# Relation layer of a four-layer graph network: edges taken in an order by relation that is built on the chip

### Which function is being tuned?

```python
def _L0_gnn_ref(x, edge_index, W1_0, W1_1, b1, W2_0, W2_1, b2): ...   # two Chebyshev convolutions
def _L1_gnn_ref(nodes, W_msg, b_msg, w_ih, w_hh, ...): ...            # messages, GRU gates, layer norm

def _L2_gnn_ref(feat, src, dst, etypes, W_rel, film_rel, h_bias, loop_w):
    hW = jnp.einsum('nd,rdo->rno', feat, W_rel)        # 4 relations, 128 -> 128
    hF = jnp.einsum('nd,rdo->rno', feat, film_rel)     # 4 relations, 128 -> 256
    m = hW[etypes, src]
    fw = hF[etypes, dst]
    gamma, beta = fw[:, :out_feat], fw[:, out_feat:]
    m = jax.nn.relu(gamma * m + beta)
    h = jax.ops.segment_sum(m, dst, num_segments=N)
    return h + h_bias + feat @ loop_w

def _L3_gnn_ref(x, edge_index, W_neigh, b_neigh, W_self, b_self):
    neigh = jax.ops.segment_sum(x[src], dst, num_segments=x.shape[0])
    return (neigh @ W_neigh.T + b_neigh) + (x @ W_self.T + b_self)
```

### What does the change do?

A new stage `Order` in phase a sorts the edges by relation on the chip: it makes masks of the four relations, counts and ranks by matmuls, starts each relation at a full tile, and scatters a record of two row numbers for each edge into a table in DRAM by 100 indirect DMAs. These stand in GpSimd's queue after place 5 of `d0a`. The table comes back at the end of phase b. `Film` then works on 104 tiles (26 blocks) in that order. It gathers source rows and destination rows from one table that holds both kinds, so there is no second gather that mends. It loads the tile's relation into a register of PE and multiplies each tile once, with the weights which that register selects, and scatters the messages by row number. The masks are gone, and so is the self update of the destination rows, which is now made in `d2`, with normalization and transposes. `s3` fetches its rows by a new column instead of a load and a mend. The weaving weights in phase c change (`each`).

```diff
+            if b == 0 and self.window_after is not None:
+                self.window_after(sp)
...
-    DX, DY, DH, D2, G = 13, 5, 2, 4, 2
+    DX, DY, DH, D2, G = 13, 5, 2, 2, 2
...
+class Order(Stage):
...
+        def load(b):
+            sp.wait_ge(self.table.stored, 16)
+            sp.dma_start(self.relation[:, :], self.args["relation_columns"]).then_inc(self.loaded, 16)
+
+        def clear(b):
+            sp.wait_ge(self.link, 2)
+            sp.dma_start(c.order_table.rearrange("(p j) k -> p (j k)", p=P), self.nothing[:, :]).then_inc(self.cleared, 16)
+
+        return [(0, load), (2, clear)]
...
+        def put(b):
+            pool.wait_ge(self.cleared, 16)
+            pool.wait_ge(self.link, 12)
+            for i in range(c.tiles):
+                nc.gpsimd.indirect_dma_start(
+                    out=c.order_table, out_offset=bass.IndirectOffsetOnAxis(ap=self.at[:, i:i + 1], axis=0),
+                    in_=self.record[:, i], in_offset=None, bounds_check=c.order_table.shape[0] - 1,
+                    oob_is_err=False).then_inc(self.placed, 16)
+
+        return [(8, put)]
...
+        def ones(b):
+            dve.wait_ge(self.loaded, 16)
+            for r in range(NREL):
+                last = nc.vector.tensor_scalar(self.is_one[:, r * T:(r + 1) * T], self.relation[:, :], float(r), None, ALU.is_equal)
+            last.then_inc(self.link, 1)
...
+        def placing(b):
+            step(8)
+            for r in range(NREL):
+                part = self.inside[:, r * T:(r + 1) * T]
+                last = nc.vector.scalar_tensor_tensor(part, part, self.first_row[:, r:r + 1], self.is_one[:, r * T:(r + 1) * T], ALU.add, ALU.mult)
+            last.then_inc(self.link, 1)
...
+        def records(b):
+            link = c.at_src[:, :, 1].bitcast(I32)
+            nc.vector.scalar_tensor_tensor(self.parts[:, 0:T], link, float(HALO - c.first_node_row), c.src_row[:, :], ALU.add, ALU.subtract)
+            nc.vector.scalar_tensor_tensor(self.parts[:, T:2 * T], link, float(c.order_tiles * P), self.place[:, :], ALU.add, ALU.subtract)
+            nc.vector.tensor_scalar(self.record[:, :, 1], c.slot_of[:, :], HALO, None, ALU.add).then_inc(self.between, 1)
+            dve.wait_ge(self.between, 8)
+            for k in range(2):
+                part = self.parts[:, k * T:(k + 1) * T]
+                last = nc.vector.scalar_tensor_tensor(part, link, float(c.wide), part, ALU.is_lt, ALU.mult)
+            last.then_inc(self.between, 1)
+            dve.wait_ge(self.between, 9)
+            nc.vector.scalar_tensor_tensor(self.record[:, :, 0], self.parts[:, 0:T], float(c.first_node_row), c.src_row[:, :], ALU.add, ALU.add)
+            nc.vector.tensor_tensor(c.third_at[:, :], self.parts[:, T:2 * T], self.place[:, :], ALU.add).then_inc(self.link, 1)
+
+        return [(1, ones), (3, spread_out), (5, starts), (6, placing), (7, records)]
...
+        def count(b):
+            pe.wait_ge(self.link, 1)
+            for r in range(NREL):
+                last = nc.tensor.matmul(self.bank[0:T, r:r + 1], self.is_one[:, r * T:(r + 1) * T], c.ones[:, 0:1], start=True, stop=True)
+            last.then_inc(self.counted, 1)
+
+        def rank(b):
+            pe.wait_ge(self.link, 4)
+            for r in range(NREL):
+                to, wide = self.bank[:, r * T:(r + 1) * T], self.wide[0:T, r * P:(r + 1) * P]
+                nc.tensor.matmul(to, c.earlier[:, :], self.is_one[:, r * T:(r + 1) * T], start=True, stop=False)
+                nc.tensor.matmul(to, wide, c.earlier[0:T, 0:T], start=False, stop=True)
+                last = nc.tensor.matmul(self.bank[:, NREL * T + r:NREL * T + r + 1], wide, c.ones[0:T, 0:1], start=True, stop=True)
+            last.then_inc(self.ranked, 1)
+
+        def through(b):
+            pe.wait_ge(self.link, 5)
+
+        return [(2, count), (4, rank), (6, through)]
...
-    DX, DD, DR, DN, DH, DY = 7, 6, 3, 2, 2, 2
+    DX, DR, DN, DH, DY = 8, 6, 2, 2, 3
...
-        def load(b):
-            if b >= self.DD:
-                sp.wait_ge(self.y_ready[1], b - self.DD + 1)
-            sp.dma_start(self.xd[:, b % self.DD], slot_rows(self.dests, b, P)).then_inc(self.loaded.of(b), 16)
-
-        def load_rel(b):
-            if b >= self.DR:
-                sp.wait_ge(self.masked[1], b - self.DR + 1)
-            sp.dma_start(self.rel[:, b % self.DR], c.relation_row[:, b * BLK:(b + 1) * BLK].to_broadcast([P, BLK])).then_inc(
-                self.rel_loaded.of(b), 16)
-
-        def store(k, out, b):
-            sp.wait_ge(self.y_ready[k], b + 1)
-            sp.dma_start(slot_rows(out, b, P), self.y[k][:, b % self.DY]).then_inc(self.stored[k].of(b), 16)
-
-        def store_msg(b):
-            sp.wait_ge(self.msg_ready, b + 1)
-            sp.dma_start(slot_rows(c.msg, b, P, HALO), self.msg[:, b % self.DY]).then_inc(self.msg_stored.of(b), 16)
-
-        return [(2, load), (6, load_rel), (12, lambda b: store(0, self.s_out, b)), (13, lambda b: store(1, self.d_out, b)), (14, store_msg)]
+        def store(b):
+            sp.wait_ge(self.y_ready, b + 1)
+            sp.dma_start(slot_rows(self.s_out, b, P), self.y[:, b % self.DY]).then_inc(self.stored.of(b), 16)
+
+        return [(12, store)]
...
         nc, c = self.nc, self.c
 
-        def bring(b):
-            if b >= self.DX:
-                pool.wait_ge(self.y_ready[0], b - self.DX + 1)
+        def bring(k, b):
+            if b >= self.depth[k]:
+                if k == 0:
+                    pool.wait_ge(self.y_ready, b - self.DX + 1)
+                else:
+                    pool.wait_ge(self.norm_ready[1], b - self.DR + 1)
             for t in range(TPB):
-                i = b * TPB + t
                 nc.gpsimd.indirect_dma_start(
-                    out=self.xs[:, b % self.DX, t], out_offset=None, in_=self.table,
-                    in_offset=bass.IndirectOffsetOnAxis(ap=c.src_row[:, i:i + 1], axis=0),
-                    bounds_check=self.table.shape[0] - 1, oob_is_err=False).then_inc(self.brought.of(b), 16)
-
-        def mend(b):
-            self.brought.wait(pool, b)
+                    out=self.x(k, b)[:, t], out_offset=None, in_=self.table,
+                    in_offset=bass.IndirectOffsetOnAxis(ap=c.order[:, b * TPB + t, k:k + 1], axis=0),
+                    bounds_check=self.table.shape[0] - 1, oob_is_err=False).then_inc(self.brought[k].of(b), 16)
+
+        def send(b):
+            pool.wait_ge(self.msg_ready, b + 1)
             for t in range(TPB):
-                i = b * TPB + t
                 nc.gpsimd.indirect_dma_start(
-                    out=self.xs[:, b % self.DX, t], out_offset=None, in_=self.mend,
-                    in_offset=bass.IndirectOffsetOnAxis(ap=c.mend_at(i), axis=0),
-                    bounds_check=self.mend.shape[0] - 1, oob_is_err=False).then_inc(self.mended.of(b), 16)
-
-        return [(2, mend), (0, bring)]
+                    out=c.msg, out_offset=bass.IndirectOffsetOnAxis(ap=c.order[:, b * TPB + t, 1:2], axis=0),
+                    in_=self.msg[:, b % self.DY, t], in_offset=None, bounds_check=c.msg.shape[0] - 1,
+                    oob_is_err=False).then_inc(self.msg_stored.of(b), 16)
+
+        return [(0, lambda b: bring(0, b)), (1, lambda b: bring(1, b)), (14, send)]
...
-        def mask(k, b):
-            dve.wait_ge(self.hT_ready[k], b + 1)
-            if k == 0:
-                self.rel_loaded.wait(dve, b)
-            if b >= 1:
-                dve.wait_ge(self.multiplied[k], b)
-            for q in range(NREL):
-                last = nc.vector.scalar_tensor_tensor(self.hm[k][:, q], self.rel[:, b % self.DR], float(q), self.hT[k][:, b % self.DH],
-                                                      ALU.is_equal, ALU.mult)
-            last.then_inc(self.masked[k], 1)
-
-        def add(k, b):
-            dve.wait_ge(self.updated[k], b + 1)
+        def add(b):
+            dve.wait_ge(self.updated, b + 1)
             if b >= self.DY:
-                self.stored[k].wait(dve, b - self.DY)
-            nc.vector.tensor_tensor(flat(self.y[k][:, b % self.DY]), self.p_u[:, :], flat(self.x(k, b)), ALU.add).then_inc(self.y_ready[k], 1)
+                self.stored.wait(dve, b - self.DY)
+            nc.vector.tensor_tensor(flat(self.y[:, b % self.DY]), self.p_u[:, :], flat(self.x(0, b)), ALU.add).then_inc(self.y_ready, 1)
...
-        def update(k, b):
-            pe.wait_ge(self.hT_ready[k], b + 1)
-            if k == 1:
-                pe.wait_ge(self.y_ready[0], b + 1)
-            elif b >= 1:
-                pe.wait_ge(self.y_ready[1], b)
+        def update(b):
+            pe.wait_ge(self.hT_ready[0], b + 1)
+            if b >= 1:
+                pe.wait_ge(self.y_ready, b)
             nc.tensor.matmul(self.p_u[:, :], c.unit_rows[:, :], c.bias["h_bias"], start=True, stop=False)
             for t in range(TPB):
-                last = nc.tensor.matmul(self.p_u[:, t * P:(t + 1) * P], self.hT[k][:, b % self.DH, t * P:(t + 1) * P],
```

(132 more changed lines are left out.)

88 lines of the change are left out of this document (82 added, 6 removed).

### What did one profiled run look like?

One profiled execution on the slowest core, in us unless ns is written; L12 is line 12 of the kernel. 1 busy time (PEld: TensorE's weight loads), 2 busy tenths in 40 slices (PEclk: granted clock), 3 DMA queues, 4 the chain that ended last, 5 costly groups with the idle time before them and its releaser, 6 DMA issues. The chain is left out here.

```text
span 2748.1 us, 52500 instructions
## 1 busy us (share of the span) xinstructions
PE 2298.4 (84%) x14940; PEld 1869.4 (68%) x14940; DVE 2156.6 (78%) x8553; ACT 1953.4 (71%) x4986; POOL 1239.0 (45%) x1193
## 2 busy tenths in 40 slices
PE   5668886887899588999999999689999998877763
PEld 1257765776789455667677666578889998767653
DVE  9878886774577289998888999888888887898641
ACT  1268886885577588988787898666666667789641
POOL 7767776727600488321111122356444200077176
PEclk9979998999999699999999999789999999999887
DMA  4466656868898355554444444444444436965762
GB/s 118 126 174 181 178 163 191 243 195 245 243 241 230 117 151 168 170 161 132 143 129 142 124 155 141 130 134 123 132 132 130 118 100 190 301 176 162 195 192 68
DMA packets 586010, 449.70 MB, mean 164 GB/s; under 512 B 48778, under 2 KB 487045, under 8 KB 585716
## 3 DMA queue, kind: packets, MB, share of 16 engines
q1 hardware_dynamic: 552948, 414.75, 51.4%
q0 software_dynamic: 32768, 31.53, 5.3%
HBM read 285.17 MB, written 181.84 MB: 170 GB/s over the span
## 5 line engine op out<-in xcount | busy, mean ns | idle before, releaser
L234 POOL TENSOR_TENSOR b_g_ln_rstd<-b_g_ln_var,minus_half 128x4 f32<-128x4 f32 x126 | 153.3, 1216 | 494.7 <-DVE b_g_ln_var L218 494.7
L442 POOL DMA_INDIRECT c_arena<-d_x,at_src x100 | 99.7, 997 | 272.9 <-DMA c_arena<-s_x 244.9
L442 POOL DMA_INDIRECT n_rows<-d_x,at_src x100 | 111.8, 1118 | 210.4 <-DMA n_rows<-s_x 182.9
L1839 PE MATMUL b_p_y<-b_center,b_g_eT 128*128 128x128 f32 x1008 | 197.6, 278 | 7.1 <-DVE b_g_eT L1668 7.1
L1840 PE MATMUL b_p_y<-b_center,b_g_nT 128*128 128x128 f32 x1008 | 196.3, 277 | 0.0
L1780 ACT ACTIVATE b_g_zn<-b_p_y,b_g_ln_rstd 128x128 f32<-128x128 f32 x504 | 143.8, 373 | 56.2 <-POOL b_g_ln_rstd L234 56.2
L2061 PE MATMUL c_p_f<-n_rows,c_arena 128*128 128x256 f32 x800 | 176.8, 379 | 0.0
L1839 PEld LDWEIGHTS b_p_y<-b_center,b_g_eT 128*128 128x128 f32 x1008 | 153.8, 191 | 31.0 <-DVE b_g_eT L1668 26.8
L1731 ACT ACTIVATE b_g_h<-b_g_h,n_shift,n_rstd 128x128 f32<-128x128 f32 x392 | 162.1, 506 | 12.0 <-DMA b_g_h<-n_x 12.0
L246 ACT ACTIVATE n_rows<-n_rows,n_n_ln_shift,n_n_ln_rstd 128x128 f32<-128x128 f32 x392 | 161.3, 492 | 4.2 <-DVE n_n_ln_shift L240 2.8
L2061 PEld LDWEIGHTS c_p_f<-n_rows,c_arena 128*128 128x128 f32 x800 | 150.1, 190 | 19.4
(11 more groups left out here) (294 smaller groups left out, 7726.1 us busy)
## 6 DMA issues: line engine op xcount, KB each, us to landing
n_x<-a_n_y SPq DMA_DIRECT2D x98, 256.0 KB
b_g_h<-n_x SPq DMA_DIRECT2D x98, 256.0 KB, 3.2
b_g_x<-n_x SPq DMA_DIRECT2D x98, 256.0 KB, 3.5
n_x<-b_g_y SPq DMA_DIRECT2D x98, 256.0 KB, 2.0
n_rows<-n_x SPq DMA_DIRECT2D x98, 256.0 KB, 3.2
a_n_x<-in_x SPq DMA_DIRECT2D x97, 256.0 KB, 4.4
out<-c_n_y SPq DMA_DIRECT2D x97, 256.0 KB, 3.6
a_e_window<-msg SPq DMA_DIRECT2D x56, 256.0 KB, 3.8
```

Of the source, the lines that this page charges most:

```text
L234: self.nc.gpsimd.tensor_tensor(self.part(self.m.rstd, b)[:, 0], self.part(self.m.var, b)[:, 0], minus_half[0:self.rows, :], ALU.pow).then_ ...
L442: nc.gpsimd.indirect_dma_start(out=self.x(b)[:, t], out_offset=None, in_=table, in_offset=bass.IndirectOffsetOnAxis(ap=column(b * TPB + t) ...
L1839: nc.tensor.matmul(to, self.eT[:, i % self.ED, part], c.center[:, :], start=True, stop=False)
```

### How fast was the old version?

| engine | busy us | share of the span |
|---|---|---|
| PE (matmul) | 2298.4 | 84% |
| PEld (weight load) | 1869.4 | 68% |
| DVE | 2156.6 | 78% |
| ACT | 1953.4 | 71% |
| POOL | 1239.0 | 45% |

### Faster or slower?

The kernel now needs 2.1% more time.

The changed kernel takes 2809.39 us, the median of 4 runs (2806.43 to 2810.16), against 2751.92 us for the kernel before on the same chip: a ratio of 1.0209, 95% interval 1.0192 to 1.0227. It is slower by 57.5 us, or 2.1% (between 1.9 and 2.3% by the interval).

The account below looks back on a forecast made before the run. It took GpSimd's queue to bound the first destination stage's gathers in phase a, and TensorE the old relation stage. From 2752 us, 125 us more in phase a and 35 us less in phase c gave 2842 us, range 2765 to 2895.

Parts of the forecast that it names:

- the third phase: Phase c, from the relation stage through the destination and message stages: forecast to gain about 35 us.
- The stall in the first phase: Phase a: 100 scatters amid GpSimd's back-to-back gathers, with nothing to fill the gap, were to cost 125 us more.
- The relation stage: Phase c: TensorE sets the pace before; afterwards the stage was expected at about 455 us, 85 us less.
- the price of an indirect DMA: Relation stage: 1.11 us each plus about 0.25 us between two, so 424 us for 312 on GpSimd.
- The register load that picks the relation's weights: Relation stage, PE's queue: 208 loads, some 0.7 us each with register arithmetic, about 145 us, partly hidden.
- the matmuls with the relation's weights: Relation stage: three quarters of 93.4 + 176.8 us of matmuls taken out, about 203 us.
- The destination stage behind it: Phase c: normalization, update and more node blocks were to make 105 us become 185, so 80 us back.
- ACT's work: Destination stage after the relation stage: about 190 us of ACT work, with 112 more passes at 0.41 us.
- The message stage behind that: Phase c, after the destination stage: fewer node blocks, 30 us less.
- a way to a lower time: Whole kernel: strongest way to not slower, half the scatters (60 us) hidden, about 2700 us; faster 0.13, same 0.02.

### Why was the prediction right, and which of its sizes were off?

**The main cause.** The kernel became slower because 100 scatters, which write the order of the edges to DRAM, were put into GpSimd's queue between gathers that the rest of the chip was about to need. They held the queue for 129 us (98.4 us busy, 30.5 us between them), and the first phase became 115.8 us longer. With these scatters moved to a stretch where GpSimd was idle, and nothing else changed, the kernel took 2692.2 us: 117 us less than the changed kernel, and 2.2% less than the kernel before (ratio 0.978, interval 0.9764 to 0.9796). With half of them moved it took 2737.8 us. Against that loss stood a gain of 58 us in the third phase.

**The stall in the first phase.** The prediction said that the gathers of the first destination stage run back to back, so that a block of 128 us in their queue delays all that follows, and that woven node blocks can't fill the gap, since each engine takes its instructions in order. It forecast 125 us; measured were 115.8. The trace shows both parts. DVE waited 107.8 us for one set of gathered rows, and PE waited 107.2 us behind it at a node block. From the first gather of this stage to the last it was 149.8 us before and 271.7 us after, 121.9 us more for 129 us of scatters. So about 7 us were absorbed among the gathers, near the 8.9 us that GpSimd itself had waited there. Another 6.5 us were won behind the last gather (355.0 us to the next phase before, 348.5 after), and these the forecast left out. The step from half of the scatters to all of them bears this out: 50 more scatters, 64.5 us of queue, made the row of gathers 64.8 us longer. The mean granted clock in the 125 us around the stall was 0.55 of full, between the two levels of 1.2 and 2.4 GHz, with PE busy 16 of 125 us; in the 140 us behind it, with PE busy 115 us, it was 0.98.

**The relation stage.** The prediction said that TensorE sets its pace before, and that after the change GpSimd does, with 312 indirect DMAs. The second half is shown: with the 104 message scatters taken from GpSimd the stage fell from 432.7 to 397.5 us, DVE's wait for gathered rows (40.4 us) went away, and ACT was busy 369 us of the stage, so GpSimd was the limit and ACT the next one. The first half rests on TensorE's busy share before, 94% against DVE's 82%; no run tested it. The gain was under-sized: 110 us (542.8 to 432.7) against 85 forecast. Of the 25 us, 20 are the price of an indirect DMA. It was put at 1.36 us, from a mean of 1.11 us in the old stage and a pause of 0.25 us, though the pauses read from the trace were 0.29 to 0.30 us; it took 1.00 us and 0.29 us of pause, 1.29 us, so 404 us of queue and not 424. The register load that picks the relation's weights was put at about 0.7 us with its arithmetic; it took 0.465 us, and without all 208 of them the stage was only 9 us shorter. A third size was off without reaching the end of the stage: the matmuls with the relation's weights were to fall to a quarter, 68 of 270 us, and took 107 us, as each that is left counts for more busy time (300 ns against 221 ns for the wider ones). PE's busy time in the stage fell by 160 us and DVE's by 111 us; the stage became 110 us shorter, down to what GpSimd's queue allowed.

**Why a gather cost 1.11 us before.** The price was a mean that the change itself took away: half of these gathers took 1.00 us and some took 1.5 us. In the trace of the kernel before the long ones lie beside the masks, here two of them (start us, us; the first two lines are GpSimd, the third DVE):

```profile
1857.80 1.43 POOL L1934 DMA_INDIRECT c_arena<-n_x,src_row  x1 [0.30 <-issue]
1859.53 1.50 POOL L1934 DMA_INDIRECT c_arena<-n_x,src_row  x1 [0.30 <-issue]
1857.67 2.50 DVE L1964 SCALAR_TENSOR_TENSOR c_arena<-c_arena 128x512 f32<-128x512 int32 x4 [1.44 <-ACT c_arena L1997]
```

Of the 200 gathers of the stage, 45 took more than 1.1 us, and every one of them overlaps a mask; of the 122 that overlap none, the longest took 1.07 us. After the change, without masks, the longest of 312 indirect DMAs of the stage took 1.08 us, though 76 of them overlap an addition of DVE on 128x512 values, one operand of which is the result of a matmul in PSUM. The masks read both operands from SBUF. The second phase shows the same without any masks: 34 of its 100 gathers took more than 1.1 us, up to 1.5 us, beside DVE operations on 128x512 values, most of them with both operands in SBUF, and their mean is 1118 ns in both kernels. No run took the masks out alone, and no run shows why a gather takes longer beside such operations.

The Trainium skill's page "DMA: Bandwidth & Descriptors", section "SWDGE vs HWDGE vs iDMA", says that for a DMA issued from GpSimd a core of that engine computes the descriptors in software. The trace agrees as far as it can: GpSimd is shown busy for 0.98 us for a scatter of 128 records of two 32-bit numbers, and for 0.99 us for a scatter of 128 messages of 512 bytes. Here the price goes with the instruction and not with the bytes.

**The destination stage behind it.** The prediction forecast 80 us more for the normalization, the transposes and the self update that moved there, with more node blocks beside them; measured were 70.4. With that work left out again the stage took 115.5 us instead of 177.4, so 62 us are the moved work; the other 8.5 us go with more node blocks (about 24 against 20), which no run changed alone. The term that was too large is ACT's work, put at about 190 us: ACT was busy 158 us. Before the change the busiest in this stage were the DMA engines, at 95%, but PE and DVE stood at 86 and 82% beside them; after it, ACT is busy 158 of 177 us and the DMA engines 80%. The stage had little room for more compute, though its transfers looked like the limit.

**The message stage behind that.** Forecast 30 us less, measured 17.9 less. It has fewer node blocks (ACT's passes over node rows fell from 149 to 88), but still the same gathers, statistics and ACT passes for its own edges. This term was guessed too large; no run took the stage apart.

**The sum.** Forecast +90 us with 2842 us, measured +57.5 us with 2809.4 us. Of the 32 us between them, 25 are the relation stage, 10 the destination stage and 9 the stall; the message stage took 12 back. The prediction named a way to a lower time: half of the scatters hidden, the relation stage at 430 us and the destination stage only 30 us longer, so that the third phase gains 110 us. Its relation stage came (432.7 us); the rest did not: about a tenth of the scatters was hidden, the destination stage grew by 70 us, and the third phase gained 58 us.

### What carries over to other kernels?

A preparation step that is cheap by its busy time must be placed by the queue that it stands in: look for the stretch where that engine is idle in the trace, not for the first place where its inputs are ready. Where all engines work through one woven order, a gap in the queue that sets the pace is a gap in all of them, and filler work behind it in the order does not fill it: 100 scatters cost 117 us in one place of this kernel and nothing that could be seen in another. When matmuls and masks are saved by sorting, price the gathers and scatters that replace them first, and then the work that is pushed into the next stage. Take that price from the median and look at what lies beside the long ones: here the mean of 1.11 us held a delay that went away with the masks.

### What did the hardware show that was not expected?

A register load on PE from on-chip memory costs little even once per tile: 0.465 us of its queue, of which nine tenths were hidden behind other work in this stage (9 us for 208 loads). And 12,800 scattered records of two 32-bit numbers, written while the DMA engines were already 91% busy in that stretch of the kernel before (743 to 870 us), delayed nothing that can be seen: phase b started 1.5 us earlier than before the change.

A gather issued by GpSimd took up to 1.5 us instead of 1.0 us beside DVE operations that read both operands from SBUF (all 45 gathers over 1.1 us in the old relation stage), and stayed under 1.1 us beside operations of the same size that read one operand from PSUM (76 of 312 in the new one).
